# A new stage order for a fused Mamba2 and FP4 feed-forward kernel: four engines' bodies, an explicit PSUM bank table, and x taps issued one by one

**Profile.** One profiled execution on the slowest core, in us unless ns is written; L12 is line 12 of the kernel. 1 busy time (PEld: TensorE's weight loads), 2 busy tenths in 40 slices (PEclk: granted clock), 3 DMA queues, 4 the chain that ended last, 5 costly groups with the idle time before them and its releaser, 6 DMA issues.

```text
span 2448.1 us, 45209 instructions
## 1 busy us (share of the span) xinstructions
PE 2277.8 (93%) x14146; PEld 1948.7 (80%) x14146; DVE 2051.5 (84%) x3782; ACT 1407.7 (58%) x2932; POOL 1359.2 (56%) x1285
## 2 busy tenths in 40 slices
PE   0589999999999999999999999999999999999998
PEld 0478888888888888888888888888888888888887
DVE  7788888988888888888888888898888898888884
ACT  0366565565665555665556656656556656566553
POOL 2065555665555565565565555566564666555555
PEclk9899999999999999999999999999999999999999
DMA  3001110001110010110010110010111000111000
GB/s 98 16 10 33 35 33 17 25 27 35 33 34 25 17 34 27 34 33 26 16 33 28 33 35 26 20 30 27 35 33 32 18 25 28 33 35 33 25 8 18
DMA packets 63910, 71.15 MB, mean 29 GB/s; under 512 B 4844, under 2 KB 56816, under 8 KB 63600
## 3 DMA queue, kind: packets, MB, share of 16 engines
q1 hardware_dynamic: 61560, 66.80, 9.2%
q10 hardware_dynamic: 2040, 0.54, 0.1%
HBM read 37.97 MB, written 16.78 MB: 22 GB/s over the span
## 4 chain that ended last, share of the span: by engine, by line
PE 70%; DVE 13%; ACT 6%; issue 6%; DVEq 0%; ACTq 0%
PE bank L749 15%; PE bank L626 11%; PE bank L641 10%; PE bank L758 10%; DVE xcs L1446 4%; PE bank L727 4%; PE bank L613 2%; ACT xcs L906 2%; PE bank L722 2%; PE bank L714 2%; PE bank L697 2%; PE bank L739 2%; PE bank L754 2%; DVE xv L1264 2%; PE bank L665 1%
## 5 line engine op out<-in xcount | busy, mean ns | idle before, releaser
L1446 DVE SCALAR_TENSOR_TENSOR xcs<-xraw,cw,xcs 128x512 f32<-128x512 f32 x480 | 481.7, 1051 | 4.1 <-ACT xcs L899 4.1
L749 PE MATMUL bank<-wdown_t,ht 128*128 128x256 f32 (+1 forms) x1536 | 380.7, 389 | 40.2 <-DVE hv L1458 39.4
L749 PEld LDWEIGHTS bank<-wdown_t,ht 128*128 128x128 f32 (+1 forms) x1536 | 270.9, 189 | 115.3 <-issue 43.9
L641 PE MATMUL bank<-wgu_hi,xqt_hi 128*128 128x352 f32 x1024 | 347.1, 339 | 8.2 <-ACT arena L934 4.9
L641 PE MATMUL bank<-wgu_hi,xqt_lo 128*128 128x352 f32 x1024 | 331.1, 323 | 0.0
L641 PE MATMUL bank<-wgu_lo,xqt_hi 128*128 128x352 f32 x1024 | 330.7, 323 | 0.0
L1147 POOL TENSOR_TENSOR g<-g,arena 128x512 f32<-128x512 f32 x128 | 184.4, 1441 | 181.3 <-DVE g L1503 181.3
L946 ACT ACTIVATE he<-hv 128x704 bf16<-128x704 f32 x128 | 102.0, 797 | 303.3 <-POOL hv L1131 303.3
L1131 POOL TENSOR_TENSOR hv<-hv,hrs 128x704 f32<-128x704 f32 x128 | 177.9, 1390 | 156.3 <-DVE hrs L1468 156.3
L758 PE MATMUL bank<-wout_t,g 128*128 128x256 f32 x1024 | 252.6, 389 | 0.0
L626 PE MATMUL bank<-u2t_hi,win_hi 128*128 128x512 f32 x576 | 239.0, 415 | 0.0
(11 more groups left out here) (194 smaller groups left out, 5548.0 us busy)
## 6 DMA issues: line engine op xcount, KB each, us to landing
u_norm<-in_L_attn_u SPq DMA_DIRECT2D x32, 512.0 KB, 3.5
u_in<-in_L_attn_u SPq DMA_DIRECT2D x32, 512.0 KB, 3.5
out<-u_in SPq DMA_DIRECT2D x32, 512.0 KB, 3.0
arena<-xcs SPq DMA_DIRECT2D x96, 128.0 KB, 2.4
arena<-in_L_attn_in_proj_w SPq DMA_DIRECT2D x1, 1152.0 KB
hv<-in_L_ffn_w_down SPq DMA_DIRECT2D x1, 704.0 KB
arena<-in_L_ffn_w_gate SPq DMA_DIRECT2D x1, 640.0 KB
arena<-in_L_ffn_w_up SPq DMA_DIRECT2D x1, 640.0 KB
```

The source lines that it names most:

```text
L641: mm = nc.tensor.matmul(banks[b][:, 0:FH], x[:, k, t * P:(t + 1) * P], wt[:, k, c0:c0 + FH], start=(n == 0), stop=(n == 3 * KT - 1))
L749: nc.tensor.matmul(banks[b][:, DIM:2 * DIM], ht[0:w, t % 2, k, :], wdown_t[0:w, k, :], start=(k == 0), stop=(k == FT - 1))
L1446: dve.scalar_tensor_tensor(out=xc[h][:, m, :], in0=xraw[:, m, j:j + BLOCK], scalar=cw[:, m, j:j + 1], in1=xc[h][:, m, :], op0=ALU.mult, op ...
```

**Starting point.**

| | before |
|---|---|
| time, median of 3 (lowest to highest) | 2450.96 us (2450.39 to 2452.19) |
| profiled execution: its own time, and its span | 2449.83 us, 2448.1 us |
| TensorE matmul busy, whole span | 2277.8 us (93%) |
| VectorE, ScalarE, GpSimd busy | 2051.5 us (84%), 1407.7 us (58%), 1359.2 us (56%) |
| TensorE busy in the 1100 us from 200 to 1300 | 1065.30 us (97%), granted clock 1.00 |
| VectorE busy in the same 1100 us | 936.17 us (85%) |
| four projections of z, 24 matmuls (1083.26 to 1088.98 us) | 5.7 us, 1.4 us each |

**Task.**

```python
def reference(u, ...):                       # u: (16, 1024, 256) float32
    x = layernorm(u)
    return u + attn(x) + ffn(x)

def attn(u):                                 # Mamba2 / SSD block, 4 heads of 128, state 64
    u = layernorm(u, x_norm_w, x_norm_b)
    zxbcdt = einsum('bld,od->blo', u, l2norm(in_proj_w)) * DIM ** -0.5
    z, xBC, dt_raw = split(zxbcdt, [512, 640, 4])
    xBC = silu(causal_conv4(xBC) + conv_b)   # depthwise, 4 taps
    x, B, C = split(xBC, [512, 64, 64])
    dt = softplus(dt_raw + dt_bias)
    y = ssd_chunk_scan(x, dt, -exp(A_log), B, C) + D * x
    g = y * silu(z)
    g = g * rsqrt(mean(g ** 2) + 1e-5) * rms_w
    return einsum('bld,od->blo', g, l2norm(out_proj_w))

def ffn(x):                                  # every fp4_linear rounds both operands to FP4 in blocks of 16
    h = silu(fp4_linear(x, w_gate)) * fp4_linear(x, w_up)     # 256 -> 704
    return fp4_linear(h, w_down)                              # 704 -> 256
```

**Change tried.** New stage orders and a written-out bank table.

No instruction's shape changes. The bodies of the four compute engines list their stages in another order, and the start before the loop as well; each PSUM job gets its bank by hand instead of by rotation; the taps are called for one projection tile and one tap at a time. `carry_on` stands ahead of `with_skip` for tiles 0 and 3, so the release of y(0, 0) and y(3, 0) is now by `yd_done`. Below are the bank table, TensorE's body, ScalarE's body, GpSimd's body and VectorE's; the reordered starts are left out.

```diff
@@ -257,81 +257,82 @@
 
         jobs, ahead = [], set()
 
-        def job(*name, of_next=False):
-            jobs.append((name, len(jobs) % 8))
+        def job(bank_, *name, of_next=False):
+            jobs.append((name, bank_))
             if of_next:
                 ahead.add(name)
 
-        def ffn_jobs(t):
-            for j in range(2):
-                job("gate", t, j, of_next=(t == 0))
-                job("up", t, j, of_next=(t == 0))
-
-        def scan_in_jobs(t):
-            job("xtok", t, of_next=(t == 0))
-            job("score", t, of_next=(t == 0))
-
-        def scan_out_jobs(t):
-            job("y", t, 0)
-            job("y", t, 1)
-
-        def output_jobs(t):
-            job("sumsq", t)
-            job("out", t)
-
-        def h_turn_jobs(t):
-            job("ht", t, 0)
-            job("ht", t, 1)
-
+        job(1, "z", 3)
+        job(0, "gate", 1, 0)
+        job(2, "up", 1, 0)
+        job(7, "gate", 1, 1)
+        job(3, "up", 1, 1)
+        job(4, "xtok", 1)
+        job(5, "score", 1)
+        job(6, "z", 0)
+        job(2, "z", 2)
+        job(3, "y", 0, 0)
+        job(0, "y", 0, 1)
+        job(7, "z", 1)
+        job(6, "ht", 0, 0)
+        job(3, "ht", 0, 1)
+        job(4, "gate", 2, 0)
+        job(0, "up", 2, 0)
+        job(7, "gate", 2, 1)
+        job(1, "up", 2, 1)
+        job(6, "u", 0, of_next=True)
+        job(5, "u", 1, of_next=True)
+        job(3, "xtok", 2)
+        job(0, "score", 2)
+        job(1, "y", 1, 0)
+        job(7, "y", 1, 1)
+        job(2, "dt", of_next=True)
+        job(6, "x", 4, of_next=True)
+        job(3, "out", 0)
+        job(4, "sumsq", 0)
+        job(6, "x", 0, of_next=True)
+        job(2, "gate", 3, 0)
+        job(0, "up", 3, 0)
+        job(4, "gate", 3, 1)
+        job(1, "up", 3, 1)
+        job(6, "xtok", 3)
+        job(3, "score", 3)
+        job(7, "ht", 1, 0)
+        job(5, "ht", 1, 1)
+        job(2, "y", 2, 0)
+        job(6, "y", 2, 1)
+        job(5, "out", 1)
+        job(0, "sumsq", 1)
+        job(7, "x", 1, of_next=True)
+        job(0, "x", 2, of_next=True)
+        job(6, "x", 3, of_next=True)
+        job(4, "ht", 2, 0)
+        job(1, "ht", 2, 1)
+        job(7, "sums", of_next=True)
+        job(5, "back", of_next=True)
+        job(3, "q", 0, of_next=True)
+        job(0, "q", 1, of_next=True)
+        job(2, "y", 3, 0)
+        job(6, "y", 3, 1)
+        job(5, "out", 2)
+        job(1, "sumsq", 2)
+        job(4, "gate", 0, 0, of_next=True)
+        job(7, "up", 0, 0, of_next=True)
+        job(3, "gate", 0, 1, of_next=True)
+        job(1, "up", 0, 1, of_next=True)
+        job(5, "ht", 3, 0)
+        job(3, "ht", 3, 1)
+        job(6, "seg", 0, of_next=True)
+        job(7, "seg", 1, of_next=True)
+        job(0, "cum", 0, of_next=True)
+        job(4, "xtok", 0, of_next=True)
+        job(1, "score", 0, of_next=True)
+        job(5, "seg", 2, of_next=True)
+        job(2, "seg", 3, of_next=True)
+        job(3, "cum", 1, of_next=True)
+        job(4, "out", 3)
+        job(0, "sumsq", 3)
         x_order = [XT - 1] + list(range(ZT))
-        x_at = {1: x_order[0:2], 2: x_order[2:]}
-
-        def x_jobs(slot):
-            for m in x_at[slot]:
-                job("x", m, of_next=True)
-
-        ffn_jobs(1)
-        scan_in_jobs(1)
-        for m in range(ZT):
-            job("z", m)
-        scan_out_jobs(0)
-        h_turn_jobs(0)
-
-        ffn_jobs(2)
-        scan_in_jobs(2)
-        for k in range(KT):
-            job("u", k, of_next=True)
-        scan_out_jobs(1)
-        output_jobs(0)
-        job("dt", of_next=True)
-        x_jobs(1)
-        h_turn_jobs(1)
-
-        ffn_jobs(3)
-        scan_in_jobs(3)
-        scan_out_jobs(2)
-        output_jobs(1)
-        x_jobs(2)
-        job("sums", of_next=True)
-        job("back", of_next=True)
-        for k in range(KT):
-            job("q", k, of_next=True)
-        h_turn_jobs(2)
-
-        scan_out_jobs(3)
-        output_jobs(2)
-        ffn_jobs(0)
-        h_turn_jobs(3)
-        def decay_jobs(c):
-            for t in (2 * c, 2 * c + 1):
-                job("seg", t, of_next=True)
-            job("cum", c, of_next=True)
-
-        scan_in_jobs(0)
-        decay_jobs(0)
-        decay_jobs(1)
-        job("out", TILES - 1)
-        job("sumsq", TILES - 1)
 
 
         a_in, a_out = 0, MT * DIM
@@ -500,7 +501,7 @@
                 bank.read_by[name, t] = (by, t)
 
             bank.read_by["cum", t // 2] = (carry_done, t // 2)
-            bank.read_by["y", t, 0] = (state_done, t)
+            bank.read_by["y", t, 0] = (yd_done if t in (0, 3) else state_done, t)
             bank.read_by["y", t, 1] = (yd_done, t)
 
         def blocks(eng, body):
...
@@ -778,44 +778,48 @@
             def body(at, h, more):
 
                 nxt, other = at.plus(1), (h + 1) % 2
+                in_proj(at, "z", 3, 3 * P)
                 ffn_up(at, 1)
                 scan_in(at, h, 1)
-                for m in range(ZT):
-                    in_proj(at, "z", m, m * P)
+                in_proj(at, "z", 0, 0 * P)
+                in_proj(at, "z", 2, 2 * P)
                 scan_out(at, h, 0)
+                in_proj(at, "z", 1, 1 * P)
                 h_turn(at, 0)
-
                 ffn_up(at, 2)
+                if more:
+                    turn(nxt, "u", u2n, u2n_done)
                 scan_in(at, h, 2)
-                if more:
-                    turn(nxt, "u", u2n, u2n_done)
                 scan_out(at, h, 1)
+                if more:
+                    steps(nxt)
+                    in_proj(nxt, "x", 4, (ZT + 4) * P)
                 output(at, 0)
                 if more:
-                    steps(nxt)
-                    x_proj(nxt, 1)
-                h_turn(at, 1)
-
+                    in_proj(nxt, "x", 0, (ZT + 0) * P)
                 ffn_up(at, 3)
                 scan_in(at, h, 3)
+                h_turn(at, 1)
                 scan_out(at, h, 2)
                 output(at, 1)
                 if more:
-                    x_proj(nxt, 2)
+                    in_proj(nxt, "x", 1, (ZT + 1) * P)
+                    in_proj(nxt, "x", 2, (ZT + 2) * P)
+                    in_proj(nxt, "x", 3, (ZT + 3) * P)
+                h_turn(at, 2)
+                if more:
                     running_sums(nxt)
                     turn(nxt, "q", xn, xq_done)
-                h_turn(at, 2)
-
                 scan_out(at, h, 3)
                 output(at, 2)
                 if more:
                     ffn_up(nxt, 0)
                 h_turn(at, 3)
                 if more:
+                    log_decays(nxt, 0)
                     scan_in(nxt, other, 0)
-                    log_decays(nxt, 0)
                     log_decays(nxt, 1)
-                output(at, TILES - 1)
+                output(at, 3)
 
             blocks(pe, body)
 
@@ -1002,55 +1016,59 @@
                 nxt, other = at.plus(1), (h + 1) % 2
                 gates(at, 1)
                 score_out(at, 1)
-                z_gates(at, range(ZT - 1))
                 h_round(at, 1)
-                z_gates(at, (ZT - 1,))
+                z_gates(at, (0, 1, 2))
+                z_gates(at, (3,))
                 h_turned(at, 0)
                 if more:
                     norm_again(nxt)
-
                 gates(at, 2)
                 square(at, 0)
+                if more:
+                    turned(nxt, "u", u2t[0], u2t_hi_done, bank.filled(at, "z", ZT - 1))
                 score_out(at, 2)
                 if more:
-                    turned(nxt, "u", u2t[0], u2t_hi_done, bank.filled(at, "z", ZT - 1))
-                h_round(at, 2)
-                if more:
+                    softplus(nxt)
                     halo(nxt, other)
-                    softplus(nxt)
-                    x_round(nxt)
                     convolved(nxt, other, (0,))
                     softplus_log(nxt)
+                h_round(at, 2)
+                square(at, 1)
+                if more:
+                    x_round(nxt)
                     convolved(nxt, other, (1,))
+                gates(at, 3)
                 h_turned(at, 1)
-
-                gates(at, 3)
-                square(at, 1)
                 score_out(at, 3)
                 h_round(at, 3)
                 if more:
-                    convolved(nxt, other, (2, 3, 4))
+                    convolved(nxt, other, (2,))
+                    convolved(nxt, other, (3,))
+                    convolved(nxt, other, (4,))
                 square(at, 2)
                 if more:
                     sums_high(nxt)
+                h_turned(at, 2)
+                if more:
                     turned(nxt, "q", xqt[0], xqt_hi_done, bank.filled(at, "up", TILES - 1, 1))
-                h_turned(at, 2)
-
-                if more:
-                    silu_x(nxt, other, (0, 1))
+                    silu_x(nxt, other, (0,))
+                    silu_x(nxt, other, (1,))
+                    silu_x(nxt, other, (2,))
```

(221 more changed lines are left out.)

6 lines of the change are left out of this document (3 added, 3 removed).

**Outcome.** Change in run time: +2.0%.

| | before | after |
|---|---|---|
| time, median (lowest to highest), 4 runs each | 2450.68 us (2449.71 to 2452.19) | 2498.18 us (2489.32 to 2509.45) |
| profiled execution: its own time, and its span | 2449.83 us, 2448.1 us | 2509.45 us, 2507.7 us |
| mean granted clock of TensorE | 0.996 | 0.966 |
| TensorE matmul busy, the same 14146 matmuls | 2277.8 us | 2347.4 us |

The change made the kernel slower: the ratio is 1.0196, 95% interval 1.0154 to 1.0238. The four runs after differ by 20 us among themselves, and their mean clocks go with the times, from 0.974 in the fastest to 0.966 in the slowest, which is the profiled one.

The account below looks back on a forecast made before the run. TensorE was taken to bound the kernel, so a new order could win only its waits: 2451 - 70.7 (old waits) + 48 (new stop) = 2428, with some new bank waits 2433 us, range 2392 to 2472; chance of faster 0.54.

Parts of the forecast that it names:

- TensorE bounds the kernel, and the order can win only its waits.: TensorE, busy 97% of the time between 200 and 1300 us: a new order can win only the waits left on it.
- Most of the 70.7 us of old waits will go.: TensorE's waits for `hv` (39.4 us), `xcs` (19.0) and `state` (12.3), 2.2 us per half-sequence: most expected to go.
- A new stop for u2t of about 1.5 us per half, 48 us in all.: TensorE between y(0) and the step projection: stops up to 2.2 us per half, taken as 1.5 us, 48 us in all.
- VectorE's chain from y(0) to u2t: VectorE from y(0) to the end of `rest(u)`: 10.86 us before, 12.06 us forecast with operands 1 and `norm_apply` put in.
- TensorE's stretch from the end of y(0) to the end of y(1): TensorE ahead of the step projection: 8.45 us before, 9.85 us with z(1) moved in, then it wants u2t at once.
- The stop costs what it lasts.: TensorE's new stop ahead of the step projection, entered in the sum as 48 us: 2451 - 70.7 + 48.
- Its 5 us for new waits: Some new bank waits, which took the forecast from the summed 2428 us to 2433 us.
- The strongest way to the other side: VectorE's chain costs its full 2.2 us (70 us), or early decays or late squares add 22 us: about 2473 us.
- the early decays and late squares: Early `log_decays(0)`, whose banks wait for `h_make(0)`, or tile 3's late squares add 0.7 us per half-sequence (22 us).

**Why the prediction was wrong.**

The time was forecast at 2433 us with a range to 2472; it was 2498.18 us. The main cause: TensorE, which sets the time, now stops for 1.5 us on average once in each half, waiting for u2t (the normed and transposed input of the next half, which VectorE finishes). It stops just ahead of the step projection, between transposes and scan matmuls on one side and that projection's sixteen matmuls of 8 or 4 columns on the other, and behind 26 of the 31 such stops in the loop of the profiled run its granted clock falls from 1.00 to half for a few us. The same 14146 matmuls were busy 69.6 us longer than before. With that stop taken away (VectorE finishing u2t ahead of `h_make(2)`, its feed-forward product of tile 2, and three banks dealt otherwise) the clock stayed at 1.00 in the loop, the busy time was 2274.4 instead of 2347.4 us, and the kernel took 2394.11 us; the three banks alone left it at 2503.04 us.

Point by point:

- *TensorE bounds the kernel, and the order can win only its waits.* Right about the bound, but the second half failed: the order also sets at which clock the matmuls run, and that moved the time more than the net of all waits.
- *Most of the 70.7 us of old waits will go.* Right: none of the three waits (of the down projection for `hv`, and of the tile transposes for `xcs` and `state`) is left above 2 us. Which of the moves took away which of them was not tried apart.
- *A new stop for u2t of about 1.5 us per half, 48 us in all.* Right in place and size: 47.7 us, 32 times, 1.7 us at most. The size was partly luck: the forecast reached 1.5 us from a worked-out 2.2 us by a guess. In the half that was read, VectorE's chain from y(0) to u2t was put at 12.06 us and took 11.61; within it `norm_apply` was put at 2.74 us, as the trace before had it, and took 1.37, while the rest took 0.92 us more than forecast. TensorE's stretch from the end of y(0) to the end of y(1) was put at 9.85 us and took 1052.12 - 1041.93 = 10.19.
- *The stop costs what it lasts.* This is the step that failed. 48 us of stops were booked as 48 us, with no term for the clock of the matmuls behind them; in the profiled run they lasted 47.7 us, and the matmuls were busy 69.6 us longer than before besides. Take the 69.6 us from its 2509.45 us and 2440 us are left, 7 us from the forecast. Its 5 us for new waits were too few: 9.7 us of stops ahead of an input projection came (0.5 us before).
- *The strongest way to the other side* was said to be the full length of that chain, or the early decays and late squares: 2473 us. Neither came: the stops for u2t were 47.7 us and not 70, and the wait for the decays' bank was 1.2 us in the whole run. The time went beyond it by another way, the clock.

Could it be seen beforehand? Not from the kernel before: it stops too, 1.3 us once per half, and its clock holds at 1.00. The timeline before, around that stop:

```profile
1043.13 1.16 PE L727 MATMUL bank<-att,xdt 128*128 128x128 f32 x8
1045.60 3.05 PE L749 MATMUL bank<-wdown_t,ht 128*128 128x256 f32 x12 [1.30 <-DVE hv L1458]
```

Scan matmuls stand ahead of it as well, but behind it comes the down projection with 256 columns, at once. None of its 31 stops, 1.23 to 1.32 us long, has a clock below 1.00 behind it. In the changed kernel the short step matmuls come there first, and its stops have two lengths: all 17 of 1.50 to 1.69 us in the loop were followed by a fall, and 9 of the 14 of 1.31 to 1.35 us. So at nearly the same length the place of the stop made a difference.

With the short matmuls in the same order and no stop the clock held in every half of the loop. Such neighbours are not needed either: when the step projection alone was moved ahead in the kernel before, a stop of 3.39 us right ahead of the down projection ended at half clock too. And the recorded wait is not all of it. Where eight matmuls that nothing needs were put in the stop, the time fell by 42 us to 2455.93 us, with the mean clock at 0.988, but the clock still fell in 11 of 31 halves, in five of them with no recorded wait for u2t. That the stop at this place costs the clock is shown; what exactly brings it down in one half and not in the next stays open. What was not tried is a stop of the same length behind the step matmuls, or between two dense stages of the changed kernel.

The Trainium skill's page "TensorE: Matmul & The Clock Gate" says, in "A second HAM failure mode: psum-queue depth-cycling", that in one kernel many short pauses between groups of matmuls, as PSUM banks were cycled, made the gate swing between its two levels (1.2 and 2.4 GHz). The trace agrees that short pauses can do it: 32 of under 2 us each, a mean granted clock of 0.966, and 0.995 without them. The pauses here wait for VectorE's u2t and not for a bank, and the kernel before, with its 31 pauses for `hv`, held 0.996.

The order itself was good. Freed of that one stop it is 2.2% faster than before (ratio 0.9779, interval 0.9763 to 0.9795), which is 2448.66 - 2394.11 = 54.6 us of the 70.7 us of waits that stood on TensorE; 9.3 us of the rest are the new stops ahead of an input projection.

**What to carry to other kernels.**

Where TensorE sets the time, price a new wait on it twice: by its length, and by the granted clock of the matmuls behind it; the second can be the larger (here 73.0 us of busy time against 46.2 us of waiting, between the kernel with the stop and the one without). Ask of each stop what stands around it: in this kernel the costly stop stood among transposes, scan matmuls and matmuls of a few columns, and moving the one stage on which it waited ahead on another engine, with three banks dealt otherwise, was all it took. When the waits shrink and the time grows, compare TensorE's busy time for the same count of matmuls first, and then the clock in windows.

**What the runs showed of the hardware that was not expected.**

Stops of 1.31 to 1.69 us, the longest in the loop, are mostly followed by a stretch at half clock (26 of 31), while 31 stops of 1.23 to 1.32 us ahead of the down projection of the kernel before are not. The cost varies from half to half, and it can vary from run to run: 2489.32 to 2509.45 us with the stop, against 2391.51 to 2395.86 us without it. With the three banks alone changed, the stop being there, the runs lay within 2501.97 to 2504.13 us.

Some VectorE instructions take much less time in the new order, and one takes much more, with nothing in them changed. The taps (first line of each pair: count, busy us, mean ns) and the instructions of `norm_apply` (second line), first before, then after:

```profile
L1446 DVE SCALAR_TENSOR_TENSOR xcs<-xraw,cw,xcs 128x512 f32<-128x512 f32 x480 | 481.7, 1051 | 4.1 <-ACT xcs L899 4.1
...
L1264 DVE TENSOR_SCALAR xv<-u_norm,mv,rstd 128x256 f32<-128x256 f32 x128 | 86.8, 739 | 0.0
```

```profile
L1466 DVE SCALAR_TENSOR_TENSOR xcs<-xraw,cw,xcs 128x512 f32<-128x512 f32 x480 | 370.8, 812 | 3.2 <-ACT xcs L903 3.2
...
L1284 DVE TENSOR_SCALAR xv<-u_norm,mv,rstd 128x256 f32<-128x256 f32 x128 | 44.0, 407 | 0.0
```

The taps lost 110.9 us and `norm_apply` 42.8 us of busy time; VectorE as a whole lost 2051.5 - 1945.9 = 105.6 us. In the half that was read, `norm_apply` before (1088.55 to 1091.29 us) lies beside GpSimd's product for the attention matrix (1088.67 to 1090.08 us), and after (1043.74 to 1045.11 us) GpSimd stands idle from 1043.90 to 1045.29 us. The other way went `dtn`, one of the small steps from the step projection to dt: 176 ns in the median before, 1926 ns after, where it starts and ends with a product on GpSimd:

```profile
1057.49 1.93 DVE L1423 SCALAR_TENSOR_TENSOR dtn<-dtw,dte 128x16 f32<-128x16 f32 x1
1057.45 1.93 POOL L1119 TENSOR_TENSOR xv<-xv,xrs 128x1024 f32<-128x1024 f32 x1
```

The Trainium skill's page "SBUF — State Buffer", section "SBUF: two separate sides", has VectorE and GpSimd share one pair of ports under an exclusive lock, which a VectorE instruction takes in a two-port mode, or when it reads two operands from SBUF while GpSimd's reads SBUF too; the one that comes second then stops for the whole instruction of the other. The rows agree with that, but no run here took GpSimd's work away alone. VectorE was off the critical path but for the chain to u2t, of which `norm_apply` is a part; what the shorter taps were worth was not measured.
